# Cross-attention kernel: separate PSUM banks for turning V and P, one for the projections, and a new order of every engine's work

### What does this kernel compute?

```python
x = x + xattn(layernorm(x), ctx, ctx, mask)   # x (4, 256, 512), ctx (4, 1601, 512)
x = x + ffn_lora(layernorm(x))
# xattn: 32 query heads, 8 key/value heads, head size 128
q = rope((query @ wq) ...)                    # (4, 32, 256, 128)
k = rope((key @ wk) ...);  v = value @ wv     # (4, 8, 1601, 128), each shared by 4 query heads
attn = softmax(q @ k.T / sqrt(128) + mask)
out = (attn @ v) @ wo
```

### What was edited?

- The eight PSUM banks are dealt out anew: P keeps `a_t`, V is turned in a bank of its own, `a_v`, and the projections have one bank, `a_p`, in place of two. A projection now waits until the one before it has been read out, by ScalarE (V) or VectorE (K).
- The slot is divided in 32 ticks in place of 16 steps. For each kind of work a table gives the tick at which it stands in its engine's list. A number of 32 or more puts it in the slot behind. The scores stay evenly spaced.
- The first part of P stands at tick 17 (before: step 7 of 16) and the first product with it at tick 19 (before: step 9). The lists of all five engines are laid anew by these tables.
- The arithmetic, the shapes and the count of instructions that do it stay as they were.

The diff, cut to the banks, the tables, the waits and TensorE's list; the lists of the other engines are rewritten from the tables in the same form:

```diff
 NCH = len(KCH)
 Q_LAST = 16 * (KVH // 2 + 2 * HPG)
 SPAIRS = HPG * NCH // 2
-STEPS = HPG * NCH
+TICKS = 32
...
         s_bank = [ps(f"a_s{i}", [P, 2, 512]) for i in range(2)]
-        p_bank = [ps(f"a_p{i}", [P, 512]) for i in range(2)]
+        p_bank = ps("a_p", [P, 512])
+        v_bank = ps("a_v", [P, 512])
         t_bank = ps("a_t", [P, 512])
         o_bank = ps("a_o", [P, 512])
...
-        TAIL_J = 7
-        PV_FIRST = STEPS - TAIL_J
-        V_FILL_AT = {1: 0, 8: 1, 13: 2, 15: 3}
-        T_FILL_AT = {4: 0, 6: 1, 10: 2, 11: 3}
-        PROJ_AT = {1: 0, 5: 1, 9: 2, 13: 3}
-
-        def pv_tile(i):
-
-            if i >= PV_FIRST:
-                return 0, i - PV_FIRST
-            if i < KTILES - TAIL_J:
-                return 1, TAIL_J + i
-            return None
-
-        def split_tile(i):
-
-            if i + 2 < STEPS:
-                return pv_tile(i + 2)
-            return 0, TAIL_J + i + 2 - STEPS
-
-        PIECE_AT = [11 + 3 * q // 2 for q in range(PIECES)]
+        HALF_SLOT = TICKS // 2
+
+
+
+
+        SCORES_AT = [2 * i for i in range(HPG * NCH)]
+        WEIGHTED_AT = [19, 20, 23, 25, 27, 28, 32, 34, 35, 39, 40, 42, 43]
+        PROJECT_AT = [2, 11, 18, 26]
+        TURN_AT = [9, 16, 20, 23]
+        TURN_V_AT = [1, 8, 11, 17]
+        HIGH_AT = [17, 17, 18, 21, 24, 24, 28, 29, 29, 33, 36, 38, 40]
+        EXPS_AT = [10, 11, 20, 20, 28, 28, 36, 39]
+        COPY_AT = [11, 19, 21, 34]
+        V_HIGH_AT = [3, 9, 12, 19]
+        V_COPY_AT = [23, 32, 5, 15]
+        K_HIGH_AT = [28, 28, 30, 31]
+        ROWS_COPY_AT = [21]
+        READ_AT = [5, 11, 12, 16, 18, 25, 28, 32]
+        HALVE_AT = [13, 22, 30]
+        K_TURN_AT = [22, 28, 6, 14]
+        K_LOW_AT = [29, 30, 34, 35]
+        V_LOW_AT = [4, 11, 14, 19]
+        NORMALISE_AT = [45]
+        SUM_AT = [11]
+        INVERT_AT = [12]
+        ROWS_TURN_AT = [19]
+        LOW_AT = [10, 15, 15, 18, 24, 24, 26, 26, 30, 31, 33, 35, 35]
+        K_SUM_AT = [29, 37, 6, 19]
+        SPLIT_AT = [5]
+        STORE_P_AT = [11, 26, 29]
+        TURN_P_AT = [3, 7, 10, 10]
+        STORE_O_AT = [47]
+        LOAD_Q_AT = [18]
+        LOAD_W_AT = [23]
+        PIECE_AT = [22 + 3 * q for q in range(PIECES)]
+
+        def due(table, tick):
+
+            return [((at - tick) // TICKS, x) for x, at in enumerate(table) if at - tick in (0, TICKS)]
+
+        def homes(hs, t, left):
+
+            return [(hs, t, left), (hs, 0, left) if t == 1 else (hs - 1, 1, left + 1)]
...
                 rows, group = key_rows(j), j // 4
                 if j % 4 == 0:
                     act.wait_ge(pT_in[group], 16 * (n + 1))
-                    act.wait_ge(t_read, n * PGROUPS + group + 1)
+                    act.wait_ge(t_read, n * PGROUPS + group + 1 + READ_CREDIT)
...
-                if c >= 2:
-                    pe.wait_ge(k_mul, h * NCH + c - 1)
+                if c >= 1:
+                    pe.wait_ge(k_mul, h * NCH + c)
                 else:
-                    after(pe, vT_done, (h - 1) * NCH + c + 3)
-                project(wk_hl, p_bank[c % 2], start, width)
+                    after(pe, vT_done, h * NCH)
+                project(wk_hl, p_bank, start, width)
 
             def values(h, c):
                 start, width, _ = KCH[c]
                 if c == 0:
                     pe.wait_ge(wv_lo, h + 1)
-                if c < 2:
-                    pe.wait_ge(k_mul, h * NCH + c + 3)
+                if c == 0:
+                    pe.wait_ge(k_mul, (h + 1) * NCH)
                 else:
-                    pe.wait_ge(vT_done, h * NCH + c - 1)
-                project(wv_hl, p_bank[c % 2], start, width)
+                    pe.wait_ge(vT_done, h * NCH + c)
+                project(wv_hl, p_bank, start, width)
...
-                if i == 3:
-                    pe.wait_ge(v_lo, h * VFILLS + i)
-                else:
-                    after(pe, t_read, 2 * h * PGROUPS + (0, 2, 4)[i])
+                after(pe, v_lo, h * VFILLS + i)
                 tiles = range(4 * i, min(4 * i + 4, KTILES))
                 pe.wait_ge(vT_done, h * NCH + sum(start < (tiles[-1] + 1) * P for start, _, _ in KCH))
                 for v in tiles:
                     rows = key_rows(v)
-                    last = pe.transpose(t_bank[0:rows, (v % 4) * P:(v % 4 + 1) * P], vT[:, v * P:v * P + rows], ident[:, :])
+                    last = pe.transpose(v_bank[0:rows, (v % 4) * P:(v % 4 + 1) * P], vT[:, v * P:v * P + rows], ident[:, :])
                 last.then_inc(v_filled, 1)
 
-            def turn(n, t, h, g):
-
-                if g in (1, 3) or (t == 1 and g == 2):
-                    pe.wait_ge(t_read, n * PGROUPS + g)
-                else:
-                    pe.wait_ge(v_lo, h * VFILLS + (VFILLS if t == 1 else 1 + g // 2))
+            def turn(n, g):
+
+                pe.wait_ge(t_read, n * PGROUPS + g + READ_CREDIT)
                 if g == 0:
                     pe.wait_ge(exp_done, (n + 1) * HPG * 2)
...
-            def slot(hs, t, steps, left, refilled=None):
+            def slot(hs, t, ticks, left, refilled=None):
 
                 n = 2 * hs + t
-                here = there(n) and left >= 0
-                ahead = there(n + 1) and left >= t
-                for i in steps:
-                    if t == 0 and i in V_FILL_AT and left >= 0:
-                        fill(hs, V_FILL_AT[i])
-                    if i in T_FILL_AT and here:
-                        turn(n, t, hs, T_FILL_AT[i])
-                    if ahead:
-                        scores(n + 1, 1 - t, hs + t, i)
-                    back, j = pv_tile(i) or (0, 0)
-                    if pv_tile(i) and there(n - back) and (left >= 0 or back):
-                        weighted(n - back, t if back == 0 else 1 - t, hs if back == 0 or t == 1 else hs - 1, j)
-                    if i in PROJ_AT:
-                        x = PROJ_AT[i]
+                home = homes(hs, t, left)
+                for tick in ticks:
+                    for back, i in due(TURN_V_AT, tick):
+                        h, th, rest = home[back]
+                        if th == 0 and rest >= 0 and there(h):
+                            fill(h, i)
+                    for back, group in due(TURN_AT, tick):
+                        h, th, rest = home[back]
+                        if there(2 * h + th) and rest >= 0:
+                            turn(2 * h + th, group)
+                    if tick in SCORES_AT and there(n + 1) and left >= t:
+                        scores(n + 1, 1 - t, hs + t, SCORES_AT.index(tick))
+                    for back, j in due(WEIGHTED_AT, tick):
+                        h, th, rest = home[back]
+                        if there(2 * h + th) and rest >= 0:
+                            weighted(2 * h + th, th, h, j)
+                    if tick in PROJECT_AT:
+                        x = PROJECT_AT.index(tick)
```

More of the change, by code:

```diff
@@ L572, in prologue @@
                 load_w(wk, 1)
-                slot(-1, 1, range(STEPS), 2, wg=1)
-                slot(0, 0, range(HALF_STEP), 2)
+                slot(-1, 1, range(TICKS), 2, wg=1)
+                slot(0, 0, range(HALF_SLOT), 2)
             def head(b, g, hg, kind):
@@ L625, in low, with slot @@
                                    in1=pT_hl[0:rows, j % RING, 0, :].bitcast(F32), op=ALU.subtract).then_inc(p_lo, 1)
[L627 to L634, removed]
+            def slot(hs, t, ticks, left, b=0, refill=None, base=0):
+                home = homes(hs, t, left)
+                for tick in ticks:
+                    for back, j in due(LOW_AT, tick):
+                        h, th, rest = home[back]
+                        if there(2 * h + th) and rest >= 0:
+                            low(2 * h + th, j)
+                    for back, c in due(K_SUM_AT, tick):
+                        h, th, rest = home[back]
+                        if th == (1 if c < 2 else 0) and rest >= 1 + th and there(2 * h + th + 1):
+                            keys_sum(h + 1 + th, c)
+                    if tick in SPLIT_AT and t == 0 and left >= 1:
                         split(wv_hl, wv_hi, wv_lo, hs + 1, 2 * hs + 4, (hs + 1) * 2 * NCH)
-                    if i == 4 and t == 1 and left >= 2:
+                    if tick in SPLIT_AT and t == 1 and left >= 2:
                         split(wk_hl, wk_hi, wk_lo, hs + 2, 2 * hs + 5, (hs + 1) * 2 * NCH + NCH)
[L638 to L643, removed]
                     if refill is not None:
                         for q in range(0, PIECES, 2):
-                            if PIECE_AT[q] == base + i:
+                            if PIECE_AT[q] == base + tick:
                                 context(b, q)
@@ L660, in prologue @@
                 pool.memset(halves[:, :, :, SKP:KPAD], 0).then_inc(halves_pad_set, 1)
-                slot(-1, 1, range(STEPS), 2)
-                slot(0, 0, range(HALF_STEP), 2)
+                slot(-1, 1, range(TICKS), 2)
+                slot(0, 0, range(HALF_SLOT), 2)
```

(98 more changed lines are left out.)

132 lines of the change are left out of this document (45 added, 87 removed).

### What does the profiler show before the change?

One profiled execution on the slowest core, in us unless ns is written; L12 is line 12 of the kernel. 1 busy time (PEld: TensorE's weight loads), 2 busy tenths in 40 slices (PEclk: granted clock), 3 DMA queues, 4 the chain that ended last, 5 costly groups with the idle time before them and its releaser, 6 DMA issues. The chain is left out here.

```text
span 2649.3 us, 42424 instructions
## 1 busy us (share of the span) xinstructions
PE 2357.8 (89%) x11728; PEld 2057.4 (78%) x11728; DVE 1689.6 (64%) x2877; ACT 1749.6 (66%) x3039; POOL 1693.6 (64%) x1240
## 2 busy tenths in 40 slices
PE   7886899989888999998889999988999999968999
PEld 6775788878777888887778888877888888856886
DVE  8997666666766666667756666677666666643334
ACT  5664677777766777777767777777777777763221
POOL 5774477777776777777767777777777777661002
PEclk9998999999999999999999999999999999989999
DMA  5455566666776666667866666678766666676410
GB/s 203 179 218 204 155 195 192 190 192 192 204 213 171 193 193 190 191 192 206 218 176 187 190 193 188 192 208 220 189 192 191 190 192 189 183 204 237 154 64 32
DMA packets 776414, 494.26 MB, mean 187 GB/s; under 512 B 656352, under 2 KB 705504, under 8 KB 776320
## 3 DMA queue, kind: packets, MB, share of 16 engines
q1 hardware_dynamic: 776320, 493.13, 64.2%
HBM read 113.48 MB, written 216.01 MB: 124 GB/s over the span
## 5 line engine op out<-in xcount | busy, mean ns | idle before, releaser
L624 POOL TENSOR_TENSOR a_pT_hl<-a_pT,a_pT_hl 128x512 fp32r<-128x512 f32 (+1 forms) x832 | 1241.9, 1506 | 568.4 <-ACT a_pT_hl L707 565.3
L1013 PE MATMUL a_s<-a_kT_hl,a_qT_hl 128*128 128x402 f32 (+1 forms) x3072 | 748.8, 361 | 18.3 <-DVE a_kT_hl L867 9.7
L1052 PE MATMUL a_o<-a_pT_hl,a_v_hl 128*128 128x512 f32 (+1 forms) x2496 | 731.2, 402 | 19.3 <-POOL a_pT_hl L624 19.1
L707 ACT ACTIVATE a_pT_hl<-a_pT 128x512 fp32r<-128x512 f32 (+1 forms) x832 | 513.4, 625 | 303.3 <-PE a_o L1052 255.9
L826 DVE CUSTOM_DVE_ANT_0 probs<-a_s,a_mask 128x804 f32<-128x804 f32 (+1 forms) x512 | 505.2, 987 | 280.8 <-PE a_s L1013 254.3
L682 ACT ACTIVATE probs<-probs,a_neg_max 128x804 f32<-128x804 f32 (+1 forms) x512 | 489.9, 957 | 244.8 <-DVE a_neg_max L831 244.8
L1013 PEld LDWEIGHTS a_s<-a_kT_hl,a_qT_hl 128*128 128x128 f32 x3072 | 546.8, 192 | 76.7 <-issue 41.6
L1052 PEld LDWEIGHTS a_o<-a_pT_hl,a_v_hl 128*128 128x128 f32 (+1 forms) x2496 | 468.1, 191 | 71.7 <-POOL a_pT_hl L624 24.0
L838 DVE COPY a_halves<-probs 128x3208 uint16<-128x3208 uint16 x128 | 260.3, 2034 | 138.5 <-ACT probs L682 137.3
L975 PE MATMUL a_p<-a_ctxT_hl,a_wk_hl 128*128 128x402 f32 (+1 forms) x1536 | 302.9, 346 | 16.6 <-DVE a_ctxT_hl L947 15.9
L975 PE MATMUL a_p<-a_ctxT_hl,a_wv_hl 128*128 128x402 f32 (+1 forms) x1536 | 303.6, 347 | 5.6 <-POOL a_wv_hl L605 5.6
(11 more groups left out here) (110 smaller groups left out, 2234.5 us busy)
## 6 DMA issues: line engine op xcount, KB each, us to landing
p_scratch<-a_halves SPq DMA_DIRECT2D x192, 832.0 KB, 4.0
a_qT_hl<-q_scratch SPq DMA_DIRECT2D x64, 512.0 KB, 5.7
q_scratch<-q_out SPq DMA_DIRECT2D x7, 4096.0 KB, 12.7
o_scratch<-a_oT SPq DMA_DIRECT2D x64, 256.0 KB, 2.4
p_o_raw<-o_scratch SPq DMA_DIRECT2D x8, 2048.0 KB, 11.1
q_w_raw<-in_L_xattn_wq SPq DMA_DIRECT2D x8, 1024.0 KB, 14.7
w_raw<-in_L_xattn_wk SPq DMA_DIRECT2D x32, 256.0 KB, 3.1
w_raw<-in_L_xattn_wv SPq DMA_DIRECT2D x32, 256.0 KB, 3.1
```

What stands on the lines that cost most here:

```text
L624: pool.tensor_tensor(out=pT_hl[0:rows, j % RING, 1, :], in0=pT[0:rows, j, :], in1=pT_hl[0:rows, j % RING, 0, :].bitcast(F32), op=ALU.subtr ...
L707: act.activation(pT_hl[0:rows, j % RING, 0, :], pT[0:rows, j, :], ACT.Copy).then_inc(p_hi, 1)
L1013: last = pe.matmul(s_bank[i // 2 % 2][:, i % 2, 0:width], qT_hl[:, t, a, u * P:(u + 1) * P], kT_hl[:, b, start:start + width], start=p == ...
L1052: last = pe.matmul(o_bank[:, :], v_hl[0:rows, a, j, :], pT_hl[0:rows, j % RING, b, :], start=j == 0 and p == 0, stop=j == KTILES - 1 and p ...
```

### How long did it take before?

| | before |
|---|---|
| median of 3 runs | 2649.4 us |
| lowest and highest | 2643.46 and 2649.64 us |
| the profiled execution: its time, its span | 2651.08 us, 2649.3 us |
| busy share of the span: TensorE matmuls | 89% |
| VectorE, ScalarE, GpSimd | 64%, 66%, 64% |
| TensorE's mean granted clock | 0.98 |
| the DMA queue's packets, share of 16 engines | 64.2% |

### What was predicted before the run?

TensorE was taken to bound the attention stage, losing nearly all its lost time at the bank turning V and P. 2649 - 137 saved + 25 of new waits gave about 2537 us; predicted 2540 us, range 2485 to 2630 us.

### Did it help?

The kernel now needs 8.6% less time.

| | before | after |
|---|---|---|
| median | 2649.52 us (4 runs) | 2420.23 us (4 runs, 2416.81 to 2422.61) |
| ratio, 95% interval | | 0.9138, 0.912 to 0.9156 |
| span of the profiled execution | 2649.3 us | 2418.3 us |
| TensorE: matmuls busy, rest of the span | 2357.8, 291.5 us | 2306.8, 111.5 us |
| TensorE: matmuls in the same 140 us of attention | 663 | 751 |

The kernel became 8.6% faster, 229 us. The forecast was 2540 us with 2485 us as its lower end, so the direction was right and the size was not.

A forecast was written before the change was run, and what follows sets the result against it.

The forecast's parts named there:

- 178.3 us of its waits: TensorE's waits at the bank turning both V and P: 87.4, 51.9 and 39.0 us, 2.8 us for each of 64 slots.
- a third of the 87.4 us: TensorE's waits for ScalarE's copy of P, groups of P behind each other: 29 us expected to stay.
- 12 of the 51.9 us: TensorE's waits for VectorE's low part of V, groups of V behind each other: 12 us expected to stay.
- 25 us of new waits for the parts of P: Added to TensorE's time: P's high part queues behind pairs of exponentials on ScalarE, with GpSimd's 1506 ns still to follow.
- ScalarE's rising share: In attention, a shorter slot was to raise ScalarE's share from 75% to near 80%.
- The single projection bank: Expected to cost little, its readout having several ticks before the next projection; also named as a possible stop in every slot.
- a wait's row as the whole price of a stop: The gain of about 137 us was counted from TensorE's recorded waits at the turning bank alone.
- the 112 us that the forecast took off: Net saving over the kernel: about 137 us of turning-bank waits gained, less 25 us of new waits.
- the 39.0 us in which P waited behind V: TensorE's waits at the shared turning bank, expected to go entirely because V gets its own bank.
- the way to a slower kernel that the forecast named: ScalarE queueing with three P-part buffers, or the projection bank, stops TensorE every slot: 224 us lost, 2695 us; slower: chance 0.09.

### Why the forecast had the direction right and the size half

**The main cause.** The kernel is faster because TensorE hardly stops any more in the attention stage: its matmuls were missing from 291.5 us of the span before and from 111.5 us after, and in the same 140 us it does 751 matmuls in place of 663. The new order of the lists brings most of this. With the new lists and the old banks the kernel took 2490.52 us (ratio 0.9386), with the new banks and the old lists 2649.19 us (0.9986), with both 2420.23 us (0.9138). And the order is not TensorE's alone: putting ScalarE's exponentials two or three ticks earlier in the new order, with nothing changed in TensorE's list, gave 2579.64 us, 156 us of the gain lost.

**Right: what bounds the kernel and which waits are removable.** The forecast said that TensorE bounds the stage and that 178.3 us of its waits lie where V and P are turned. These waits fell to 5.2 us. Putting the fourth turn of P back directly behind the third gave 2483.77 us, some 60 us more, with 61.0 us of waits for the copy, so for P's turns this mechanism is shown.

**Wrong in size: how much of those waits would stay.** It kept a third of the 87.4 us and 12 of the 51.9 us, 41 us, since third and fourth group are still near each other. 2.4 and 2.8 us stayed, and this is 36 us of the error. Three ticks were not near: in the kernel after, P's fourth turn began 2.21 us after the third, and ScalarE's copy was done 1.32 us after it. With the fourth directly behind the third, 61.0 us of waits returned. The distance in TensorE's list did most of this by itself: with new banks and three turns moved in the old lists, 3.8 us of P's waits were left, although ScalarE still waited 263.8 us for VectorE's maximum. The lists of the helper engines must not spoil it, though: with ScalarE's exponentials two or three ticks earlier and TensorE's list as it is, P's waits were 22.2 us and V's 54.7 us.

**Wrong: 25 us of new waits for the parts of P.** The forecast took ScalarE's rising share as a sign of queues. ScalarE rose from 104.38 to 117.73 us in 140 and GpSimd from 102.95 to 113.01, and the waits for parts of P grew by only 2.8 us over the whole span. The single projection bank brought 9.8 us (7.3 and 3.2, where 0.7 stood before), and the waits of the scores fell by 7.6 us (13.5 to 5.9). All of TensorE's idle time outside the turning bank fell by 7 us where 25 us had been added. A busier helper was not a later one here. This is 32 us of the error.

**Wrong: a wait's row as the whole price of a stop.** 180 us of idle time went, and 231 us of span. The other 51 us were booked as busy: 2357.8 us before and 2306.8 us after for the same 11728 matmuls. The turn put back alone shows the same: 48.0 us more of idle, 15.5 us more of busy, 63.5 us more of span. The clock is at most a part of it: its mean, 0.980 before and 0.982 after, makes an estimated 9 us of the 51, and in the 140 us, at a granted clock of 1.00 in both, a matmul took 0.192 us of busy time before and 0.185 us after. In the timeline of before, a product of three matmuls is followed by the next work 0.70 us after its start (1045.62 to 1046.32 us), though it is recorded with 0.86 us, so at a stop that overlap is lost and doesn't show as idle. That this makes up the whole of the 51 us is argued, not shown:

```profile
1040.81 0.85 PE L1052 MATMUL a_o<-a_pT_hl,a_v_hl 128*128 128x512 f32 x3
1043.29 0.32 PE L1028 MATMUL a_t<-a_ident,a_vT 128*65 128x128 f32 x1 [1.63 <-DVE a_v_hl L850]
...
1043.99 0.86 PE L1052 MATMUL a_o<-a_pT_hl,a_v_hl 128*128 128x512 f32 x3
1044.97 0.81 PE L1013 MATMUL a_s<-a_kT_hl,a_qT_hl 128*128 128x402 f32 x3
1045.62 0.86 PE L1052 MATMUL a_o<-a_pT_hl,a_v_hl 128*128 128x512 f32 x3
1046.32 0.71 PE L1013 MATMUL a_s<-a_kT_hl,a_qT_hl 128*128 128x402 f32 x3
```

The start at 1044.97 us comes 0.98 us after the one before it, 0.28 us late, with no wait listed: 0.16 us of this is booked as busy, and 0.12 us is a gap. The Trainium skill says under "Perfetto Trace Analysis", Identifying the Most-Contended Engine, that matmul busy share is a poor measure of how near TensorE is to its limit, and names the share of weight loading as one of two better ones. This trace agrees: weight loading took 2057.4 us before and 2067.0 us after, the same work, and its share rose from 78% to 85%, while the matmuls' busy time shrank with no work taken away. 36, 32 and 51 us make the 119 us between the 112 us that the forecast took off (137 less 25) and the 231 us of span that went.

**Wrong in attribution: the banks.** The forecast gave the new bank for V the 39.0 us in which P waited behind V. With the banks changed alone those went, and 33.3 us came back at the single projection bank; the whole gain was 4 us. The banks pay only with the new order, where going back to the old ones costs about 66 us. The Trainium skill advises under "Perfetto Trace Analysis", Optimizing Tensor Performance, to let independent groups of matmuls rotate through different PSUM banks. The separate banks for V and P follow this and the single one for the projections goes against it; together they were worth 4 us in one order and 66 us in the other, so here the gain of the banks depended on the order of the lists.

**What the runs say of the order as a whole.** With the new banks and three turns moved in the old lists, the kernel took 2543.51 us: the stops at the turning banks were gone, and TensorE waited 63.1 us for parts of P (19.8 us with the banks alone), 23.7 us for K (15.0) and 19.9 us for V's projection (33.3). Taking away the last of these by an earlier copy gave 2547.35 us. Moving the products one step back gave 2795.51 us, since ScalarE then waited 523.2 us for them with its three buffers for the parts; this is close to the way to a slower kernel that the forecast named, and the change doesn't go it. Moving the exponentials and V's low parts one step back gave 2635.34 us, since VectorE's next copy then stood close behind the exponential and waited 337.0 us. So that consumers stand further behind what they wait for is only half of it: an instruction must stand far enough behind what it waits for and still ahead of what waits for it, on all engines at once. Which further positions the last 123 us between 2543.51 and 2420.23 us come from, one by one, was not taken apart.

### What carries over to other kernels?

Where every engine works through a fixed list, look at the idle rows of the helper engines too, though they are not the bottleneck: an instruction that waits at the head of a helper's list holds up ready work behind it, and the bottleneck pays later, under another name. Move positions on all engines together and judge by the bottleneck's whole idle time, not by the one wait that was aimed at; three of the four repairs tried on the old order only moved the loss or made it larger. When costing stops of TensorE, take more than the idle time that they add: the span grew or fell by 1.3 times that for the change and for the one turn put back, and by 1.8 times with the early exponentials, where the clock also had a part.

### What did the runs show of the hardware that was not expected?

Some instructions on VectorE and GpSimd took longer in the new order. The low part of K on VectorE had a median of 566 ns before and 1306 ns after (duration in ns, least, median, most; first the kernel before, then the kernel after):

```profile
L867 DVE TENSOR_TENSOR a_kT_hl<-a_rot,a_kT_hl x128: 560/566/1679, 244.3 to 2305.1; 128x402 fp32r<-128x402 f32 x64, 128x400 fp32r<-128x400 f32 x64
```

```profile
L887 DVE TENSOR_TENSOR a_kT_hl<-a_rot,a_kT_hl x128: 565/1306/1683, 248.4 to 2086.6; 128x402 fp32r<-128x402 f32 x64, 128x400 fp32r<-128x400 f32 x64
```

GpSimd's sum for K rose from 1064 to 1415 ns on average, VectorE's copy into halves from 2034 to 2269 ns, and VectorE's busy time from 1689.6 to 1782.3 us with no work added. Others did not: VectorE's low part of V, which reads one operand in PSUM, took 590 and 584 ns, and GpSimd's low part of P 1506 and 1463 ns. The Trainium skill says under "SBUF — State Buffer", SBUF: two separate sides, that VectorE and GpSimd share a pair of ports that one of them holds for a whole instruction, for VectorE also when it reads two SBUF operands against a GpSimd instruction that reads SBUF. The short and long durations of K's low part, and the steady ones of V's, fit that, but no row shows who held the ports. It cost TensorE little here: VectorE has 31 us free in 140, and TensorE's waits for K's low part were 3.8 us (9.7 us before).

In the kernel with ScalarE's exponentials two or three ticks earlier, a stop of TensorE of 1.64 us, which ended at 1008.92 us, was followed by a stretch at a mean granted clock of 0.59, a mix of 2.4 GHz and 1.2 GHz, in which twelve projection matmuls took 3.74 us, against 2.34 us for the same twelve in the kernel after. Windows of that kernel (window, length, busy time and count of TensorE's matmuls, its weight loads, VectorE, ScalarE and GpSimd, granted clock, DMA share, GB/s):

```profile
1006.00:1009.00 3.00, 1.36 (x8) 0.88 (x7) 0.83 (x3) 2.62 (x6) 2.92 (x4) 1.00 1.00 181
...
1010.00:1014.00 4.00, 4.00 (x16) 3.93 (x15) 1.31 (x3) 4.00 (x4) 0.35 (x1) 0.59 0.99 207
1014.00:1018.00 4.00, 4.00 (x25) 3.91 (x24) 3.77 (x8) 1.23 (x4) 2.18 (x2) 0.99 0.95 309
```

That kernel lost 159.2 us of span for 86.9 us of added idle time, and such stretches are only a small part of the other 72.3 us: its mean granted clock was 0.977 against 0.982, an estimated 16 us over the two spans. What makes the rest was not found out. Between the kernels before and after the clock matters little: its mean over the span is 0.980 and 0.982, an estimated 9 us.
